# Soft experts on four 32-column strips, first weights loaded a stage earlier, gated rows scattered with addition

### What does this kernel compute?

```python
x = x + _L0_gnn_ref(_layernorm(x), src, dst, ...)       # two rounds of graph attention
x = x + _L0_ffn_ref(_layernorm(x)[None], ...)[0]        # soft mixture of experts
x = x + _L1_gnn_ref(_layernorm(x), ...)                 # two graph convolutions
x = x + _L1_ffn_ref(_layernorm(x)[None], ...)[0]        # routed experts, top 2 of 8
```

```python
slots = jnp.einsum('bld,bles->besd', xn, d_w)
h = jax.nn.gelu(jnp.einsum('besd,edh->besh', slots, w1) + b1[:, None, :], approximate=False)
eo = jnp.einsum('besh,ehd->besd', h, w2) + b2[:, None, :]
return jnp.einsum('bkd,blk->bld', eo.reshape(b, E * S, d), c_w)
```

### What does the change do?

Five things change together.

1. Soft experts: the slots of an expert (128x32) become the stationary operand and its first weights (192 columns) the moving one. The results of four experts go to four strips of 32 columns, `k` outside and the expert `j` inside, so that neighbouring matmuls go to different strips; the second product is ordered likewise. The bias is added by DVE, the gelu comes on ACT for four experts at once, two transposes turn the result. Biases are loaded for four experts at a time by ACT's queue, four DMAs of each kind.
2. The first weights of rounds 0 and 1 are loaded by SP in the slot stage (`HiddenWeights`). For that, a partition holds six neighbouring feature rows instead of every 128th: `layer_norms` deals the columns (`dealt`) and `phi` is read the same way. The second weights lie in `disp`, three tiles deep.
3. In each round the second product comes ahead of the next hidden layer.
4. Routed experts: `out` is first filled with `R.X` in `route`; then DVE multiplies each block's rows by their gates (node and gate lie side by side in `R.slots`) and POOL scatters them into `out` with addition. `combine` and the stores into `out_table` are gone. A scatter is issued when the one before it has landed, and the gather of block j+2 stands behind that wait.
5. The iota of 1280 numbers moves from the set-up to the edge counts, where DVE waits for it.

The diff, cut to its core (the old `soft_experts` and `combine` are printed above):

```diff
+        to, at = H[:, b, :], X[:, b, 0:D]
+        if dealt:
+            to, at = to.rearrange("p (k q) -> p k q", k=KD), at.rearrange("p (q k) -> p k q", k=KD)
+        last = nc.vector.tensor_scalar(to, at, W.mv[:, b, 0:1], W.rstd[:, b:b + 1], ALU.subtract, ALU.mult)
...
+            nc.gpsimd.iota(R.nodes[:], [[1, P]], 0, 0, **lax).then_inc(s_iota, 1)
...
+            layer_norms(nc, dve, chain, R.H, R.X, W, row=s_row, dealt=l2)
...
-                sp.dma_start(ph[:, k, :], phi[k * P:(k + 1) * P].rearrange("p e s -> p (e s)")).then_inc(s_w[k], 16)
+                sp.dma_start(ph[:, k, :], phi.rearrange("(p k) e s -> p k (e s)", k=KD)[:, k, :]).then_inc(s_w[k], 16)
...
+class HiddenWeights:
+
+
+    def __init__(self, c, w1):
+        self.tiles = [c.sb(f"w1{s}", [P, 4, KD, HID]) for s in range(2)]
+        self.loaded = [c.sem(f"w1{s}") for s in range(2)]
+        self.w1 = w1
+
+    def load(self, sp, g):
+        rows = self.w1[g * 4:g * 4 + 4].rearrange("e (p k) h -> p e (k h)", k=KD)
+        sp.dma_start(self.tiles[g % 2][:].rearrange("p e k h -> p e (k h)"), rows).then_inc(self.loaded[g % 2], 16)
...
+        @block.sync
+        def _(sp):
+            for g in range(2):
+                hidden_weights.load(sp, g)
...
+def soft_experts(nc, R, name, hidden_weights, b1, w2, b2, slotsT, eo, room):
...
+        w1t, s_w1 = hidden_weights.tiles, hidden_weights.loaded
...
+        w2t = [room[0:HC, s * 4 * D:(s + 1) * 4 * D].rearrange("p (e d) -> p e d", e=4) for s in range(3)]
+        b2t = room[:, 12 * D:13 * D]
+        hT = room[0:HC, 13 * D:13 * D + 2 * P].rearrange("p (m q) -> p m q", m=2)
+        b1t, h = c.sb("b1t", [P, 2, HID]), c.sb("h", [P, 2, HID])
+        psH = [c.ps(f"psH{s}", [P, BANK]) for s in range(2)]
...
+            for g in range(G):
+                e = slice(g * 4, g * 4 + 4)
+                if g >= 2:
+                    sp.wait_ge(s_h, g - 1)
+                    hidden_weights.load(sp, g)
+                for m in range(2):
+                    n = g * 2 + m
+                    if n >= 3:
+                        sp.wait_ge(s_e, n - 2)
+                    sp.dma_start(w2t[n % 3], w2[e, m * HC:(m + 1) * HC, :].rearrange("e p d -> p e d")).then_inc(s_w2[n % 3], 16)
...
+            def hidden_bias(g):
                 for j in range(4):
...
+                    act.dma_start(b1t[32 * j:32 * j + 32, g % 2, :], b1[g * 4 + j].partition_broadcast(32)).then_inc(s_b1[g % 2], 16)
+
+            def outer_bias(g):
+                for j in range(4):
+                    act.dma_start(b2t[32 * j:32 * j + 32, :], b2[g * 4 + j].partition_broadcast(32)).then_inc(s_b2, 16)
+
+            hidden_bias(0)
+            hidden_bias(1)
+            outer_bias(0)
+            for g in range(G):
+                if g:
+                    act.wait_ge(s_out, g)
+                    outer_bias(g)
+                    if g + 1 < G:
+                        act.wait_ge(s_biased, g)
+                        hidden_bias(g + 1)
+                act.wait_ge(s_biased, g + 1)
+                nc.scalar.activation(h[:, g % 2, :], h[:, g % 2, :], ACT.Gelu).then_inc(s_gelu, 1)
+                act.wait_ge(s_turn, g + 1)
+                if g:
+                    act.wait_ge(s_e, g * 2)
+                nc.scalar.copy(hT, psT[:]).then_inc(s_turned, 1)
...
+            def biased(g):
+                dve.wait_ge(s_b1[g % 2], 64 * (g // 2 + 1))
+                dve.wait_ge(s_h, g + 1)
+                if g >= 2:
+                    dve.wait_ge(s_turn, g - 1)
+                nc.vector.tensor_tensor(h[:, g % 2, :], psH[g % 2][:, 0:HID], b1t[:, g % 2, :], ALU.add).then_inc(s_biased, 1)
+
+            for g in range(G):
+                biased(g)
+                dve.wait_ge(s_e, g * 2 + 2)
+                dve.wait_ge(s_b2, 64 * (g + 1))
+                nc.vector.tensor_tensor(eo[:, g, :].rearrange("p (a d) -> p a d", a=2), psE[g % 2][:, :, 0:HALF],
+                                        b2t.rearrange("p (a d) -> p a d", a=2), ALU.add).then_inc(s_out, 1)
...
+            def hidden(g):
+                pe.wait_ge(s_w1[g % 2], 16 * (g // 2 + 1))
+                if g >= 2:
+                    pe.wait_ge(s_biased, g - 1)
+                for k in range(KD):
+                    for j in range(4):
+                        last = nc.tensor.matmul(psH[g % 2][32 * j:32 * j + 32, 0:HID], slotsT[:, k, g * P + j * SLOTS:g * P + (j + 1) * SLOTS], w1t[g % 2][:, j, k, :],
+                                                start=(k == 0), stop=(k == KD - 1))
+                last.then_inc(s_h, 1)
+
+            for g in range(G):
+                hidden(g)
+                pe.wait_ge(s_gelu, g + 1)
+                if g:
+                    pe.wait_ge(s_turned, g)
+                for m in range(2):
+                    last = nc.tensor.transpose(psT[:, m, :], h[:, g % 2, m * HC:(m + 1) * HC], R.ident[:])
+                last.then_inc(s_turn, 1)
+                pe.wait_ge(s_turned, g + 1)
+                if g >= 2:
+                    pe.wait_ge(s_out, g - 1)
+                for m in range(2):
+                    n = g * 2 + m
+                    pe.wait_ge(s_w2[n % 3], 16 * (n // 3 + 1))
+                    for a in range(2):
+                        for j in range(4):
+                            last = nc.tensor.matmul(psE[g % 2][32 * j:32 * j + 32, a, 0:HALF], hT[:, m, 32 * j:32 * j + 32], w2t[n % 3][:, j, a * HALF:(a + 1) * HALF],
+                                                    start=(m == 0), stop=(m == 1))
+                    last.then_inc(s_e, 1)
...
+            nc.gpsimd.iota(numbers[:], [[1, ROWS]], 0, 0, allow_small_or_imprecise_dtypes=True).then_inc(s_numbers, 1)
...
+            dve.wait_ge(s_numbers, 1)
+            chain(nc.vector.tensor_copy(nodes[:], numbers[:]))
...
+            sp.dma_start(out[0:(NB - 1) * P, :].rearrange("(b p) d -> p b d", p=P), R.X[:, 0:NB - 1, :]).then_inc(s_st, 16)
+            sp.dma_start(out[(NB - 1) * P:NODES, :], R.X[0:LAST, NB - 1, :]).then_inc(s_st, 16)
...
+            sp.wait_ge(s_st, 48)
...
+            nc.gpsimd.iota(pair[:, :, :, 0], [[P, NB], [0, TOP]], 0, 1).then_inc(s_c, 1)
...
+                                                 in_=pair[:, b, k, :], in_offset=None).then_inc(s_sc, 16)
...
+            nc.vector.tensor_copy(pair[:, :, :, 1].bitcast(F32), best[:, :, 0:TOP])
...
                 sp.dma_start(b2t[s], b2[ds(e, 1)].squeeze(0).partition_broadcast(P)).then_inc(s_b2[s], 16)
 
-            def store(i, s):
-                sp.wait_ge(s_add, i * 2 + s + 3)
-                sp.dma_start(out_table[ds((i * 2 + s) * P, P), :], y[s]).then_inc(s_st[s], 16)
-
             load(0, 0, first=True)
...
+            def gather(j):
+                pool.wait_ge(s_turn, j + 1)
+                nc.gpsimd.indirect_dma_start(out=rows[j % 2], out_offset=None, in_=rows_table,
+                                             in_offset=bass.IndirectOffsetOnAxis(ap=R.slots[:, j, 0:1], axis=0)).then_inc(s_rows[j % 2], 16)
+
+            gather(0)
+            gather(1)
+            for j in range(MB):
+                if j:
+                    pool.wait_ge(s_put, 16 * j)
+                    pool.sem_inc(s_landed, 1)
+                if j + 2 < MB:
+                    gather(j + 2)
+                pool.wait_ge(s_scaled, j + 1)
+                nc.gpsimd.indirect_dma_start(out=out, out_offset=bass.IndirectOffsetOnAxis(ap=R.slots[:, j, 0:1], axis=0), in_=y[j % 2], in_offset=None,
+                                             bounds_check=NODES - 1, oob_is_err=False, compute_op=ALU.add).then_inc(s_put, 16)
+            pool.wait_ge(s_put, 16 * MB)
...
+                dve.wait_ge(s_landed, j + 1)
                 nc.vector.tensor_tensor(y[s].rearrange("p (a d) -> p a d", a=2), psY[:, :, 0:HALF], b2t[s].rearrange("p (a d) -> p a d", a=2), ALU.add).then_inc(s_add, 1)
+                dve.wait_ge(s_add, j + 3)
+                gate = R.slots[:, ds(j, 1), 1:2].squeeze(1).bitcast(F32)
+                nc.vector.tensor_scalar(y[s], y[s], gate, None, ALU.mult).then_inc(s_scaled, 1)
...
-def combine(nc, R, name, out_table, out):
...
+            with Scope(nc, "hw") as c:
+                hidden_weights = HiddenWeights(c, A["L0_ffn_w1"])
+                soft_slots(nc, R, "m2", disp, slotsT, hidden_weights)
+                soft_experts(nc, R, "m3", hidden_weights, A["L0_ffn_b1"], A["L0_ffn_w2"], A["L0_ffn_b2"], slotsT, eo, disp[:])
```

More of the change, by code:

```diff
@@ L119, in blk, with layer_norms @@
     return t[:, ds(b, 1), :].squeeze(1)
-def layer_norms(nc, dve, chain, H, X, W, weight=None, bias=None, row=None):
+def layer_norms(nc, dve, chain, H, X, W, weight=None, bias=None, row=None, dealt=False):
     for b in range(NB):
@@ L1226, in _ @@
-            sp.wait_ge(s_w1[0], 32)
-            load(0, 1)
-            with sp.Fori(0, G - 1) as g:
-                for s in range(2):
-                    load(g + 1, s)
+            for g in range(G):
[8 more added lines that the diff above has]
```

(8 more changed lines are left out.)

176 lines of the change are left out of this document (24 added, 152 removed).

### Where does the old version spend its time?

The page is one execution under the profiler, slowest core; times in us unless marked ns, Lnnn a source line. Parts: engine busy times, 40 slices in busy tenths (PEclk is TensorE's granted clock), DMA queues, the critical chain, the costliest instruction groups (busy, mean ns, idle before and its releaser), DMA issues. The chain is left out here.

```text
span 4782.8 us, 79878 instructions
## 1 busy us (share of the span) xinstructions
PE 4034.4 (84%) x19821; PEld 2831.3 (59%) x19822; DVE 2685.6 (56%) x8357; ACT 1759.6 (37%) x4794; POOL 1474.6 (31%) x1530
## 2 busy tenths in 40 slices
PE   6989994899939899968882787986889993899996
PEld 4567773455516577745551334556887773788885
DVE  4489999688873699978889620019950113000002
ACT  0067773588820122236662410117940000111110
POOL 0156662577701477747772000000000001000001
PEclk9999996899969999989996897898999995999998
DMA  3289992688822799958882006600000001915153
GB/s 110 77 286 310 315 315 88 201 293 295 294 102 70 240 340 340 345 209 293 295 293 88 27 0 160 183 0 0 0 24 0 24 0 34 349 46 224 53 210 134
DMA packets 225551, 796.99 MB, mean 167 GB/s; under 512 B 35830, under 2 KB 61394, under 8 KB 225486
## 3 DMA queue, kind: packets, MB, share of 16 engines
q0 software_dynamic: 117040, 566.13, 34.3%
q1 hardware_dynamic: 107358, 226.95, 14.4%
q10 hardware_dynamic: 1088, 3.15, 0.3%
HBM read 866.74 MB, written 26.59 MB: 187 GB/s over the span
## 5 line engine op out<-in xcount | busy, mean ns | idle before, releaser
L683 PE MATMUL l_psZ<-X,ident 128*128 128x396 f32 (+3 forms) x2656 | 808.8, 427 | 2.5 <-DMA X<-fs,near_src 2.4
L881 POOL DMA_INDIRECT a_g<-fs,pair_src x664 | 701.3, 1056 | 235.4 <-issue 103.0
L619 POOL DMA_INDIRECT X<-fs,near_src x664 | 633.7, 954 | 337.8 <-DVE l_zr L651 180.5
L957 PE MATMUL a_psO<-a_g,a_sel 128*128 128x396 f32 (+1 forms) x1992 | 702.5, 500 | 11.7 <-DVE a_g L905 11.5
L683 PEld LDWEIGHTS l_psZ<-X,ident 128*128 128x128 f32 x2656 | 496.6, 190 | 191.4 <-DMA X<-fs,near_src 5.4
L936 ACT ACTIVATE a_g<-a_g,L 128x99 f32<-128x99 f32 (+1 forms) x1494 | 529.9, 428 | 152.5 <-DMA a_g<-fs,pair_src 150.4
L957 PEld LDWEIGHTS a_psO<-a_g,a_sel 128*128 128x128 f32 x1992 | 362.2, 190 | 277.2 <-issue 74.2
L680 PE MATMUL l_psZ<-fd,l_spread 128*128 x1328 | 450.3, 420 | 48.0 <-ACT l_spread L596 48.0
L913 DVE TENSOR_TENSOR acc<-acc,a_psO 128x386 f32 (+2 forms) x664 | 343.5, 559 | 96.1 <-PE a_psO L957 93.7
L1923 PEld LDWEIGHTS r_psH<-r_rowsT,r_w 128*128 128x128 f32 x2916 | 332.0, 193 | 16.3 <-DMA r_w<-in_L_ffn_w 9.5
L1923 PE MATMUL r_psH<-r_rowsT,r_w 128*128 128x128 f32 x2916 | 332.3, 276 | 9.1 <-DMA r_w<-in_L_ffn_w 9.1
(11 more groups left out here) (358 smaller groups left out, 5676.9 us busy)
## 6 DMA issues: line engine op xcount, KB each, us to landing
r_w<-in_L_ffn_w SPq DMA_DIRECT2D x54, 3456.0 KB
l_dsts<-near_rows SPq DMA_DIRECT2D x166, 256.0 KB, 5.9
m_w<-in_L_ffn_w SPq DMA_DIRECT2D x64, 576.0 KB, 6.9
X<-fs,near_src POOLq DMA_INDIRECT x664, 5.6
a_g<-fs,pair_src POOLq DMA_INDIRECT x664, 4.6
H<-in_L_ffn_b SPq DMA_DIRECT2D x27, 384.0 KB, 3.5
moe_out<-H SPq DMA_DIRECT2D x27, 384.0 KB, 2.3
X<-in_x SPq DMA_DIRECT2D x2, 3456.0 KB, 21.0
```

What stands on the lines that cost most here:

```text
L619: nc.gpsimd.indirect_dma_start(out=g[:, n % RING, :], out_offset=None, in_=fs, in_offset=bass.IndirectOffsetOnAxis(ap=R.near_src[:, n:n + ...
L683: last = nc.tensor.matmul(psZ[k][:, a, 0:hi - lo], R.ident[:], g[:, j, lo:hi], start=False, stop=True, skip_group_check=True)
L881: nc.gpsimd.indirect_dma_start(out=g[:, n % RING, 0:width], out_offset=None, in_=table, in_offset=bass.IndirectOffsetOnAxis(ap=R.pair_src[ ...
L957: last = nc.tensor.matmul(psO[j][:, a, 0:hi - lo], sel[:, j, k, :].bitcast(F32), g[:, j * 2 + k, lo:hi], start=(k == 0), stop=(k == 1))
```

### How fast was the old version?

| | us |
|---|---|
| median of 3 runs | 4786.64 (4782.01 to 4792.12) |
| the profiled execution | 4784.53 |
| its span, first to last instruction | 4782.8 |
| soft slots, 2792.6 to 2898.0 | 105.4 |
| soft experts, 2898.8 to 3096.7 | 197.9 |
| routed experts, 4064.2 to 4741.2 | 677.0 |
| after the last routed block, 4741.2 to 4782.8 | 41.6 |

### What happened to the run time?

The edit saved 1.5% of the run time.

The changed kernel takes 4720.31 us (median; 4706.55 to 4725.81), the kernel before 4789.38 in the same rounds: a ratio of 0.9851, interval 0.9838 to 0.9865. It is faster by 69 us where I forecast 124, and lies outside the range. The profiled execution took 4725.81 us, its span is 4724.0, 58.8 less than before.

A forecast was written before the change was run, and what follows sets the result against it. PE was taken as the main bound, with a bias wait starting the soft experts and DMA in the combine. 4784.5 - 93 (soft experts) - 34 (end) + 1.2 + 1.5 = 4660, or 4662 for the median; range 4645 to 4712.

The forecast's parts named there:

- Their DMA: Soft experts' transfers: 37.0 MB at 386 GB/s take 96 us, with ends of 270 and 409 GB/s.
- The sign that I had named: Soft experts: the forecast counts as wrong if the transfer rate stays under 300 GB/s.
- My rival: Soft experts: weights stay at 270 GB/s, perhaps because of 96 partitions; stage 146 us, total 4703; chance 0.10.
- a stage that I gave 105: Soft experts: 96 us of transfers plus start, idle and end give 105 us instead of 197.9, saving 93.
- as the sum had it: Soft experts' round: 13.5 us of DMA against a chain of 12.8, so narrowly bound by transfers.
- The four strips: Soft experts' matmuls: four strips work side by side; 48 hidden records take 2.8 us, second product 2.6, at full clock.
- The bias wait: Start of the soft experts: no wait for biases above 10 us, where PE stood 22.46 us before.
- The loads in the slot stage: Slot stage: loading 4.7 MB of weights early costs nothing, 12 us of DMA beneath 105 us with idle DMA.
- The end: After the last routed sum: 8 us with gate and scatter instead of 41.6, saving 34 us; landing taken as 7.
- The routed experts kept 99% of PE: Routed experts: the added gating and scatters cost 0 us, PE still at 99%; landings up to 26 us are free.
- The dealt read: Layer norm: DVE's read costs at worst 0.95 us a block instead of some 0.6, adding 1.5 us in all.
- the iota's 1.2: Edge counts: the iota moved out of the set-up delays the fill on POOL that DVE waits on, adding 1.2 us.

The follow-up runs named there:

- w1_undealt: The changed kernel with first weights in runs of 768 bytes as before, one transfer an expert, norm and slots undealt; 4712.76 us, ratio 0.9842.
- scatter_only: The kernel before with only the gated scatter with addition into `out` and no `combine`, soft experts as before; 4754.95 us, ratio 0.9934.
- the last kernel: The changed kernel with second weights folded onto 128 partitions, both biases added as products on PE, next hidden layer issued ahead; 4646.57 us, ratio 0.9698.
- w2_128parts: The changed kernel with second weights' same bytes and runs written onto 128 partitions, three experts a transfer, soft output not computed; 4672.95 us, ratio 0.9753.

### Why was the prediction wrong?

**The step that failed** is the rate in "Their DMA": "the routed experts, whose runs have 1152 and 768 elements like the new ones here, reach 386 and 409. I take 386". I gave all 37.0 MB one rate and took it from transfers whose runs are long. The first weights did come at that rate, but the second ones came at 190 GB/s and the biases at 224. The second weights are slow because they go to 96 partitions, and slower still because the change puts four experts into one transfer (one at a time, 240): in the same runs of 3072 bytes they come at 349 to 360 onto 128 partitions. The routed experts' fast transfers differ from them in partitions as well as in runs, and I compared runs alone. w1_undealt shows how little the runs are worth here: with 768-byte runs put back, the time is the same. The sign that I had named, a rate under 300 GB/s, is there (224 in the stage).

My rival named the 96 partitions with a "perhaps", at a chance of 0.10 and at 270 GB/s, so it too fell short. That 270 was a mean already. In the trace of before, 2795 to 3075, the queue of the weights reads:

```profile
q1 hardware_dynamic: 29928, 35.51, 48.9%
```

These are 136.9 us, 259 GB/s. If the first weights, half of the bytes, had the 297 that their short runs reach alone, the second ones had some 230 (my estimate; no view of before shows the two apart).

Term by term, at 386 GB/s against measured: first weights 36.7 us, 36.9; second weights 48.9, 99.2; biases 10.2, 17.6. That is 57.9 us too little in a stage that I gave 105 and that took 163.3; nothing else is needed. With the second weights on 128 partitions the stage takes 110 us and the kernel 4673, 11 above the forecast, with rounds 14 us apart and bound narrowly by their transfers as the sum had it.

The Trainium skill, "DMA: Bandwidth & Descriptors", section "Rules for kernel authors", asks for 128 partitions and a megabyte or more to a transfer for the highest bandwidth. On the partitions the traces agree (349 to 426 GB/s on 128, 182 to 240 on 64 and 96); on the size they don't at 96, where 288 KB a transfer went at 240 and 1152 KB at 190. It was the rule to weigh here in place of the one that I took. The same page's section "The descriptor swizzle" has an engine write one port in a transfer to 128 partitions and puts partitions 0 to 63 behind half of the ports. That could make 64 partitions slow, but no row here shows a port. By this map 96 partitions (two thirds of the bytes behind half of the ports) would be half as fast again as 64, an estimate; with four rows to a partition 64 had 182 GB/s and 96 had 190. Why fewer partitions are slow stays open.

**What was right.** The four strips work side by side: 48 hidden records in 2.16 us at full clock, 0.045 us apart, closer than the 0.058 that I took for a floor, with 48 weight loads among them; 4.07 at half the clock, where I had 3.8. The 32 of the second product take 2.79 us at full clock (2.6) and 5.46 at half (5.1). The Trainium skill, "TensorE: Matmul & The Clock Gate", section "Part 3: Packing small matmuls", lets a load overlap only with matmuls on another group of rows; the trace disagrees here too, with 48 loads among those 48 records on the same rows. The bias wait fell below 10 us (9.63). The stage is bound by its transfers, with PE waiting for weights. The loads in the slot stage cost that stage nothing (104.86 of 106.00 us). The end gave 32.2 us of 34, with a landing of 5.5 us for 7; scatter_only confirms it alone. The routed experts kept 99% of PE: POOL's gathers waited 117 us for scatters, and PE waited for a gather once, 1.0 us in the first block.

**What was off by little.** The dealt read costs DVE 0.89 us a block where I had 0.95 at worst, 3.0 us more for ten blocks (8.95 for 5.98). ACT's squares, one every 0.83 us before, now follow it every 0.89, so the norm ends only 0.8 us later where I had 1.5 (2.4 by the traces, less the 1.5 that stood there already). Of the other 1.0 ahead of the soft experts, 0.5 stand at the wait for `phi`. Between the soft experts and the router the time grew by 4.4 us, with the iota's 1.2 in it; the other 3 I have not traced.

### What carries over to other kernels?

When a stage is bound by transfers, split its bytes by transfer before you take a rate from another stage, and compare partitions, rows to a partition and run length one by one: here one rate for all hid a kind at 384 GB/s and another at about half of that. Weights whose rows number 192 are worth folding onto 128 partitions (two experts, three rows each), even if the products then take three pieces of 64 rows: that was 51 us here. Small broadcast rows sent each round on the same engines cost more than their bytes (17.6 us for 10.2 at the rate of the routed experts); added as a product with a column of the identity they cost PE 2.2 us a round at full clock (0.53 and twice 0.85 in the last kernel) and one load of 0.12 MB.

### What did the runs show of the hardware that I had not expected?

- Onto 64 or 96 partitions the second weights came in at 182 to 240 GB/s, onto 128 at 349 to 426, worked out as above, with the DMA engines full.
- On 96 partitions it counts how the rows are packed (190 GB/s with four experts' rows to a partition, 240 expert by expert, 218 with two runs of 6144 bytes); on 128 neither three or four rows (349, 360) nor 3072 or 9216 bytes (349, 350) did.
- On 96 partitions with four rows each the DMA engines don't end together: from 3047 on their share is 0.85, 0.65, 0.20 and 0.08 in windows of 3 us, and PE gets the last first weights at 3055.74. On 128 (w2_128parts) the share goes from 1.04 over 0.65 to 0.00. What holds some engines longer isn't shown.
- Runs of 768 bytes onto 128 partitions reach 297 GB/s alone.
- One core drew 413 to 423 GB/s for 70 us.
- Records of four strips follow one another every 0.045 us with their weight loads between them, and products of 64 rows from two row halves to four strips overlap too: 24 records of 384 columns in 2.14 us, 0.089 each.
